# Sorting edges with one-hot matmuls: a fifth of each permutation goes through indirect DMA writes

**Trace summary.** One profiled execution on the slowest core, in us unless ns is written; L12 is line 12 of the kernel. 1 busy time (PEld: TensorE's weight loads), 2 busy tenths in 40 slices (PEclk: granted clock), 3 DMA queues, 4 the chain that ended last, 5 costly groups with the idle time before them and its releaser, 6 DMA issues.

```text
span 1228.6 us, 15656 instructions
## 1 busy us (share of the span) xinstructions
PE 1077.8 (88%) x4911; PEld 801.5 (65%) x4911; DVE 1036.2 (84%) x1462; ACT 679.7 (55%) x1257; POOL 370.0 (30%) x379
## 2 busy tenths in 40 slices
PE   4979889677776762899999998899999999999998
PEld 2569447565655551455555554798888889889896
DVE  8999999899999998999999998857677677664934
ACT  5600310277777753788888887676655664232320
POOL 2000000477777772666666660000012000000000
PEclk9989889877778865899999999899999999999999
DMA  5000000377777782566676774200000120010002
GB/s 183 35 9 1 26 18 1 97 213 214 214 213 215 211 201 58 165 194 198 193 197 195 199 183 103 87 1 26 1 18 26 59 69 18 1 43 1 1 1 85
DMA packets 41861, 122.06 MB, mean 99 GB/s; under 512 B 6772, under 2 KB 7054, under 8 KB 41780
## 3 DMA queue, kind: packets, MB, share of 16 engines
q0 software_dynamic: 28160, 93.74, 27.9%
q1 hardware_dynamic: 13620, 27.30, 6.6%
HBM read 115.79 MB, written 5.22 MB: 98 GB/s over the span
## 4 chain that ended last, share of the span: by engine, by line
PE 50%; ACT 24%; DVE 15%; issue 4%; DMA 3%; POOL 2%; ACTq 2%; SPq 0%; DVEq 0%
PE bank L813 11%; PE bank L773 9%; PE bank L759 8%; ACT counts L999 8%; PE bank L829 7%; PE bank L616 7%; ACT hot L886 4%; PE bank L667 4%; ACT arena L884 4%; ACT bank L972 3%; DMA arena<-left_table,arena 3%; POOL arena L534 2%; DVE counts L1214 2%; ACT hot_t L962 2%; ACT arena L957 2%
## 5 line engine op out<-in xcount | busy, mean ns | idle before, releaser
L534 POOL DMA_INDIRECT arena<-left_table,arena x352 | 348.5, 990 | 382.7 <-DVE arena L1414 219.0
L721 PE MATMUL bank<-arena,hot 128*128 128x512 f32 x352 | 177.4, 620 | 4.0 <-DVE den_parts L1533 4.0
L667 PE MATMUL bank<-xr_hi,hot_t 128*128 x176 | 99.2, 564 | 64.3 <-ACT bank L972 64.3
L813 PE MATMUL bank<-counts_r,ns 128*128 128x512 f32 (+2 forms) x720 | 137.1, 349 | 0.0
L813 PEld LDWEIGHTS bank<-counts_r,ns 128*128 128x128 f32 x720 | 125.6, 188 | 10.4
L999 ACT ACTIVATE counts<-bank 128x1280 f32 x88 | 108.9, 1238 | 34.0 <-issue 22.6
L1443 DVE SCALAR_TENSOR_TENSOR arena<-bank,arena 128x1024 f32<-128x1024 f32 x88 | 107.7, 1224 | 7.6 <-PE bank L667 4.8
L732 PE MATMUL bank<-arena 128*128 128x512 bf16 x528 | 112.1, 348 | 0.5 <-ACT counts L999 0.5
L616 PE MATMUL bank<-arena 125*125 125x160 f16 (+1 forms) x640 | 99.9, 332 | 12.4 <-DVE arena L1272 12.4
L1445 DVE TENSOR_REDUCE arena<-arena 128x16 f32<-128x1024 f32 x88 | 107.4, 1220 | 3.0
L1529 DVE TENSOR_TENSOR arena<-arena 128x1024 f32<-128x1024 f32 x88 | 107.1, 1217 | 0.0
(11 more groups left out here) (243 smaller groups left out, 2150.4 us busy)
## 6 DMA issues: line engine op xcount, KB each, us to landing
arena<-left_table,arena POOLq DMA_INDIRECT x352, 3.8
arena<-in_x_dram SPq DMA_DIRECT2D x18, 256.0 KB, 4.7
arena<-in_L_gnn_W_dram SPq DMA_DIRECT2D x8, 512.0 KB, 5.7
arena<-in_L_gnn_W_dram SPq DMA_DIRECT2D x2, 1536.0 KB, 10.6
arena<-in_L_gnn_W_dram SPq DMA_DIRECT2D x3, 1024.0 KB, 5.3
left_table<-arena SPq DMA_DIRECT2D x10, 260.0 KB, 2.1
out_dram<-state SPq DMA_DIRECT2D x9, 256.0 KB
arena<-in_L_gnn_Wl_dram SPq DMA_DIRECT2D x1, 1024.0 KB, 9.3
```

The source lines that it names most:

```text
L534: g.indirect_dma_start(out=gathered[n % DEPTH][:, i, :], out_offset=None, in_=left_table, in_offset=bass.IndirectOffsetOnAxis(ap=src_of[:, ...
L667: ins_ = t.matmul(bank[:, 2 * (n % ZRING) + i, :], mine, part[:, bass.ds(at, 1), :].rearrange("p b n -> p (b n)"), start=False, stop=(part ...
L721: t.matmul(bank[:, psum, :], as_float(hot[c % 4]), w[:, i, :], start=(i == 0), stop=(i == 1))
L813: ins_ = t.matmul(bank[:, SUM_BANKS[part][k], 0:n], lhs, rhs, start=(s == 0 and half == 0), stop=(s == NB - 1 and half == 1))
```

**Starting point.**

| | before |
|---|---|
| median of 3 runs | 1232.05 us (1230.88 to 1233.2) |
| profiled execution | 1230.68 us, span 1228.6 us, granted clock 0.924 |
| PE busy | 1077.8 us (88%) |
| DVE busy | 1036.2 us (84%) |
| ACT busy | 679.7 us (55%) |
| POOL busy | 370.0 us (30%) |
| line 616 (`pick`), PE | 640 matmuls, 99.9 us busy |
| line 534 (gathers), POOL | 352 indirect transfers, 348.5 us busy |

**Computes.**

```python
# attention over the edges (src, dst)
xl = (x @ Wl).reshape(-1, HEADS, C)
xr = (x @ Wr).reshape(-1, HEADS, C)
h = jax.nn.leaky_relu(xl[src] + xr[dst], NEG_SLOPE)
e = jnp.einsum('ehc,hc->eh', h, att)
...
denom = jax.ops.segment_sum(ex, dst, num_segments=N_NODES)
...
out = jax.ops.segment_sum(msg, dst, num_segments=N_NODES)
...
# in each of the three convolutions
agg = jax.ops.segment_sum(msg, dst, num_segments=n)
```

**Modification.** The last 32 of the 160 columns (`HOT`, `SHARE` = 32) leave the one-hot matmuls, so each pass has 8 batches. In their place VectorE packs the `dst` and `src` of these columns as pairs (`moving`) and their new places as integers (`place_i`); GpSimd issues 32 indirect transfers a pass, each writing 125 pairs of 8 bytes to their places in a DRAM table; SyncE loads the whole table back, and VectorE adds it to the PSUM banks when it evicts them. GpSimd zeroes a tile at the start and SyncE writes the two tables from it. In `sync` the load back of the first pass stands between the stores of the first five left tiles and those of the rest.

```diff
+    SHARE = 2 * BATCH
-    BATCHES = EJ // BATCH
+    BATCHES = (EJ - SHARE) // BATCH
+    HOT = slice(EJ - SHARE, EJ)
...
+            s.wait_ge(zeros_ready.sem, 1)
+            for table, n in zip(moved, (EP, P)):
+                s.dma_start(table..., back[0:n, ...]).then_inc(d_zeros, 16)
...
+            def load_back(nth, n):
+                s.wait_ge(d_zeros, 32)
+                s.wait_ge(d_moved[nth], 16 * SHARE)
+                s.dma_start(back[0:n, ...], moved[nth]...).then_inc(d_back[nth], 16)
+            store_tiles(0, SPLIT_FIRST)
+            load_back(0, EP)
+            store_tiles(SPLIT_FIRST, NB)
+            load_back(1, P)
...
+            g.memset(back, 0.0).then_inc(*zeros_ready.up())
...
+            def scatter(nth):
+                g.wait_ge(d_zeros, 32)
+                g.wait_ge(moves_ready.sem, 2 * nth + 2)
+                for j in range(SHARE):
+                    g.indirect_dma_start(out=moved[nth], out_offset=bass.IndirectOffsetOnAxis(ap=place_i[R0, j:j + 1], axis=0),
+                                         in_=moving[R0, j, :], in_offset=None).then_inc(d_moved[nth], 16)
+            scatter(0)
+            scatter(1)
...
-                for j in range(EJ):
+                for j in range(EJ - SHARE):
...
+            def move_last(nth):
+                if nth:
+                    v.wait_ge(d_back[0], 16)
+                v.tensor_copy(moving.rearrange("p j w -> p w j")[R0], halves[R0, :, HOT]).then_inc(*moves_ready.up())
+                if nth:
+                    v.scalar_tensor_tensor(place_i[R0, :], place_lo[R0, HOT], float(NC), place_hi[R0, HOT], ALU.mult, ALU.add).then_inc(*moves_ready.up())
+                else:
+                    v.tensor_copy(place_i[R0, :], place[R0, HOT]).then_inc(*moves_ready.up())
...
             place_edges(LOW, EJ)
+            v.wait_ge(*vo.now())
+            move_last(0)
             hot_batches(0, EP, EJ, place_hi, place_lo)
             beside_pick(0, SPLIT_FIRST)
             v.wait_ge(picked.sem, BATCHES)
-            v.tensor_copy(digit_i[R0, :], bank[R0, 6, 0:EJ]).then_inc(*vo.up())
+            v.wait_ge(d_back[0], 16)
+            v.tensor_tensor(digit_i[R0, :], bank[R0, 6, 0:EJ], back[R0, 0:EJ, 0], ALU.add).then_inc(*vo.up())
...
             place_edges(HIGH, P)
+            v.wait_ge(*vo.now())
+            move_last(1)
             hot_batches(1, P, NC, place_lo, place_hi)
             beside_pick(SPLIT_FIRST, NB)
             v.wait_ge(picked.sem, 2 * BATCHES)
-            v.tensor_copy(src_of[:, :], bank[:, 7, 0:NC]).then_inc(*vo.up())
+            v.wait_ge(d_back[1], 16)
+            v.tensor_tensor(src_of[:, :], bank[:, 7, 0:NC], back[:, :, 1], ALU.add).then_inc(*vo.up())
...
```

More of the change, by code:

```diff
@@ L92, in build @@
     DIGITS_BY_VECTOR = LOW // 2
-    assert NB == 10 and E == EP * EJ and EJ % BATCH == 0 and N <= 2048 and N < PACK and SG * SK == NC and NP % LOW == 0
+    assert NB == 10 and E == EP * EJ and (EJ - SHARE) % BATCH == 0 and N <= 2048 and N < PACK and SG * SK == NC and NP % LOW == 0
     with ExitStack() as ctx:
@@ L103, in build @@
         left_table = nc.dram_tensor("left_table", (NP, TW), F32, kind="Internal").ap()
+        moved = [nc.dram_tensor(f"moved{i}", (n, 2), F32, kind="Internal").ap() for i, n in enumerate((EP * EJ, P * NC))]
         bank = ctx.enter_context(nc.psum_tensor("bank", [P, 8, 512], F32))
@@ L211, in build @@
         place, quotient = sort.take(EJ), sort.take(EJ)
-        place_hi, place_lo, src_half, dst_half = [sort.take(EJ, dt=FP16) for _ in range(4)]
+        place_hi, place_lo = [sort.take(EJ, dt=FP16) for _ in range(2)]
+        halves = sort.take(2, EJ, dt=FP16)
+        dst_half, src_half = halves[:, 0, :], halves[:, 1, :]
+        place_i, moving, back = sort.take(SHARE, dt=I32), sort.take(SHARE, 2), sort.take(NC, 2)
         iota_four = sort.take(max(NC, EJ), QUARTET, dt=FP16)
@@ L373, in build @@
         d_w, d_bias, d_w1 = [sem("w_left_in"), sem("w_right_in")], sem("bias_in"), sem("w1_in")
+        d_zeros, d_moved, d_back = sem("zeros_out"), [sem(f"moved{i}_out") for i in range(2)], [sem(f"back{i}_in") for i in range(2)]
         d_tile = [sem(f"tile{i}_out") for i in range(2)]
         d_gather = [sem(f"left{i}_in") for i in range(DEPTH)]
-        d_again = [sem(f"again{i}_in") for i in range(DEPTH)]
         d_w2 = [sem(f"w2_{i}_in") for i in range(len(W2_PARTS) - 1)]
@@ L379, in build @@
         d_affine = [sem(f"affine{i}_in") for i in range(LAYERS)]
-        vo, ao, to, go = count("vector_order"), count("scalar_order"), count("tensor_order"), count("gpsimd_order")
+        vo, ao, go = count("vector_order"), count("scalar_order"), count("gpsimd_order")
         padded, constants, digits_low, digits_high, eps_ready = count("pad_zero"), count("constants"), count("digits_low"), count("digits_high"), count("eps_ready")
@@ L386, in build @@
         digit_counts, digit_starts, base_ready, block_sums = count("digit_counts"), count("digit_starts"), count("base_ready"), count("block_sums")
-        hot_once, hot_columns, hot_src, batch_hot, picked = count("hot_once"), count("hot_columns"), count("hot_src"), count("batch_hot"), count("picked")
+        zeros_ready, moves_ready = count("zeros_ready"), count("moves_ready")
+        hot_once, hot_src, batch_hot, picked = count("hot_once"), count("hot_src"), count("batch_hot"), count("picked")
         x_averaged, x_rooted, x_scaled = ([count(f"{name}_{nth}") for nth in ("first", "second")] for name in ("x_averaged", "x_rooted", "x_scaled"))
@@ L436, in sync @@
                 load_x(t)
+            s.wait_ge(zeros_ready.sem, 1)
+            for table, n in zip(moved, (EP, P)):
+                s.dma_start(table.rearrange("(p c) w -> p (c w)", p=n), back[0:n, 0:table.shape[0] // n, :].rearrange("p c w -> p (c w)")).then_inc(d_zeros, 16)
             for name, at, n in vector_rows:
@@ L447, in sync, with store_tiles @@
             s.dma_start(b2[:, :], spread(ins["L0_gnn_b2"])).then_inc(d_bias, 16)
-            for b in range(NB):
-                s.wait_ge(tile_ready.sem, 2 * b + 1)
-                s.dma_start(left_table[b * P:(b + 1) * P, :], tile[b % 2]).then_inc(d_tile[b % 2], 16)
+            def store_tiles(first, end):
+                for b in range(first, end):
+                    s.wait_ge(tile_ready.sem, 2 * b + 1)
+                    s.dma_start(left_table[b * P:(b + 1) * P, :], tile[b % 2]).then_inc(d_tile[b % 2], 16)
+            def load_back(nth, n):
+                s.wait_ge(d_zeros, 32)
+                s.wait_ge(d_moved[nth], 16 * SHARE)
+                s.dma_start(back[0:n, 0:moved[nth].shape[0] // n, :].rearrange("p c w -> p (c w)"), moved[nth].rearrange("(p c) w -> p (c w)", p=n)).then_inc(d_back[nth], 16)
+            store_tiles(0, SPLIT_FIRST)
+            load_back(0, EP)
+            store_tiles(SPLIT_FIRST, NB)
+            load_back(1, P)
             w1_rows = w_view(ins["L0_gnn_W1"])
@@ L529, in gpsimd, with gather @@
                    allow_small_or_imprecise_dtypes=True).then_inc(*digits_high.up())
-            def gather(landed, n):
+            def scatter(nth):
+                g.wait_ge(d_zeros, 32)
+                g.wait_ge(moves_ready.sem, 2 * nth + 2)
+                for j in range(SHARE):
+                    g.indirect_dma_start(out=moved[nth], out_offset=bass.IndirectOffsetOnAxis(ap=place_i[R0, j:j + 1], axis=0), in_=moving[R0, j, :],
+                                         in_offset=None).then_inc(d_moved[nth], 16)
+            scatter(0)
+            scatter(1)
+            def gather(n):
                 for i in range(2):
@@ L534, in gather @@
                     g.indirect_dma_start(out=gathered[n % DEPTH][:, i, :], out_offset=None, in_=left_table,
-                                         in_offset=bass.IndirectOffsetOnAxis(ap=src_of[:, c:c + 1], axis=0)).then_inc(landed[n % DEPTH], 16)
+                                         in_offset=bass.IndirectOffsetOnAxis(ap=src_of[:, c:c + 1], axis=0)).then_inc(d_gather[n % DEPTH], 16)
             g.wait_ge(slots_ready.sem, 1)
@@ L541, in gpsimd @@
                     g.wait_ge(sources_kept.sem, n - DEPTH + 1)
-                gather(d_gather, n)
+                gather(n)
             for n in range(NG):
@@ L547, in gpsimd @@
                     g.wait_ge(message.sem, n - DEPTH + 1)
-                gather(d_again, n)
+                gather(n)
             g.wait_ge(flag_ready.sem, 1)
@@ L616, in pick @@
                         ins_ = t.matmul(bank[0:out_rows, psum, 0:width], rows[R0, at[0], 0:out_rows, at[1]], pick_col[n % 2][R0, at[0], 0:width, at[1]],
-                                        start=(j == 0), stop=(j == EJ - 1))
+                                        start=(j == 0), stop=(j == EJ - SHARE - 1))
                     if j % BATCH == BATCH - 1:
@@ L1275, in hot_batches @@
                             v.wait_ge(picked.sem, n - 1)
```

(16 more changed lines are left out.)

**Effect.** Slower: a run takes 2.0% more time than it did.

| | before | after |
|---|---|---|
| median | 1231.68 us (8 runs) | 1256.76 us (8 runs, 1255.68 to 1257.88) |
| ratio, 95% interval | | 1.0204 [1.0193, 1.0215] |
| profiled execution | 1230.68 us, span 1228.6 us | 1258.35 us, span 1256.5 us |
| first pass, from its first one-hot operation to the eviction (VectorE reads the sums out of PSUM) | 66.19 to 120.86: 54.67 us | 69.34 to 138.35: 69.01 us |
| second pass, the same | 167.04 to 225.33: 58.29 us | 185.17 to 252.05: 66.88 us |

The change makes the kernel 2.0% slower. The spans differ by 27.9 us, which the marks of the table share out: the first pass begins 3.15 us later, is 14.34 longer, the stretch between the passes takes 0.64 more, the second pass 8.59 more, and all that follows 1.2.

The account below looks back on a forecast made before the run. TensorE and VectorE together were taken to bound the sorting passes; with the change, held transfers would end them, at 67 us against 54.6 and 70 against 58.3. That adds 12 and 12 us, about 1256; predicted 1255 us, range 1220 to 1276.

Parts of the forecast that it names:

- Dropping two batches a pass takes away 9.6 and 10.4 us: Sorting passes, bound by TensorE and VectorE: two batches fewer save 9.6 and 10.4 us, if nothing else ends later.
- A transfer that begins inside a two-input operation waits for its end: GpSimd's transfers beside VectorE's one-hot operations: admitted only when the running operation ends, as a gather of 1.98 us was.
- About 2.45 us a transfer beside the batches, 18 out when VectorE is done: First pass: two transfers per batch, about 2.45 us each, so some 18 out after VectorE's 45 us.
- The rest at 1.25 us: First pass, after VectorE's operations end: the other 14 transfers take 17.5 us at 1.25 us each.
- 5 us from the last transfer to the table's return: End of a pass: landing and loading back the table take some 5 us, estimated from left-table stores landing in 2.1.
- 12 us longer in each pass: Both sorting passes: 67 us against 54.6 in the first, 70 against 58.3 in the second, +12 us each.
- Nothing lost outside the passes: Rest of the kernel: the forecast sum holds only the two passes' +12 and +12 us, with no term outside them.
- The rival: Both passes: transfers not held by VectorE's 16-bit operations run at 1.25 us, hide behind matmuls, about 1214 us; faster 0.25.

**Why the prediction was right, and where its steps were off.**

The prediction was 1255 us, slower by about 23; measured were 1256.76, slower by 25.1. The main cause is the one that it named: each sorting pass ends no longer on its matmuls but on a train of 32 indirect transfers, and these are held up by VectorE's one-hot operations, which read both inputs from SBUF. Four measurements carry that. With the transfers and loads left out, and a fifth of each permutation lost with them, the kernel took 1214.69 us. With half as many transfers it took 1222.84, and none of them was in the chain of waits. With the same 32 transfers a pass, but VectorE's one-hot operations cut into halves, it took 1245.16: the transfers beside them followed each other at 1.74 us instead of 2.25. With these operations cut into quarters and a short gap after every four, it took 1233.94: in its profiled execution the hold was nearly gone (64 transfers of at most 1.55 us, where the mean had been 1.65 and the longest 2.56), and 22.8 of the 25.1 us were gone in the median.

Step by step:

- *Dropping two batches a pass takes away 9.6 and 10.4 us.* Right: without the transfers the passes were 9.8 and 10.4 us shorter.
- *A transfer that begins inside a two-input operation waits for its end.* Right for the operations as they are: a transfer that began at 72.10 us, inside an operation that ended at 73.06, was done 1.07 us after that, and so was the next one after the operation that it met. The Trainium skill, "SBUF — State Buffer", section "SBUF: two separate sides", calls the port pair that VectorE and GpSimd share an exclusive lock, which a VectorE instruction with two SBUF inputs keeps from a GpSimd instruction that reads SBUF until it has finished; the transfers read their places from SBUF, and these rows agree. Its section "Who interferes with whom" tells of a probe in which `tensor_tensor` did not stall a DMA; here 19 of the first 20 transfers of the first pass were lengthened, and the measurement decides. As a general rule the step is too simple: with quarter operations one transfer of each pass waited 39.6 and 38.4 us, through more than a hundred ends, and the kernel took 1312.39 us. That it takes two inputs to hold a transfer is not shown either: no run tried other operations, and a row of the kernel before, shown in the last section, has one with a single tensor input that did it.
- *About 2.45 us a transfer beside the batches, 18 out when VectorE is done.* Somewhat too slow: 2.25 and 2.16 us, and 20 and 22 out.
- *The rest at 1.25 us.* Too fast. That pitch came from gathers (0.94 us and 0.31 between). A transfer that writes 125 pairs of 8 bytes kept GpSimd 1.19 us with VectorE idle, a pitch of 1.49. The 12 that were left took 17.9 us; the prediction had 14 of them in 17.5, so two misses offset each other here.
- *5 us from the last transfer to the table's return.* Right for the first pass, too long for the second: from the end of the last transfer to the operation that adds the table it took 5.4 us (132.97 to 138.35) and 3.8 (248.21 to 252.05). Counted from the start of the last transfer, it took 2.61 us to land in both, and the load 3.77 and 2.26.
- *12 us longer in each pass.* 14.3 and 8.6. (The terms given for the first pass add up to 67.5 us, put down as 67; for the 70 of the second none are given.) In the first pass the 1.1 us until the first transfer had been put at nothing; in the second more transfers were out early and the table came back sooner. The sum of the two, 23 for 24, is close because the misses offset each other, which is luck.
- *Nothing lost outside the passes.* Missed: the profile shows 5 us there, 3.15 of them ahead of the first pass. The stores of zeros put off the load of the left weights, and VectorE waited 2.36 us for it. With the stores issued later that wait was gone, but the median fell by only 1.0 us, within the intervals; without the scatter, and with half of it, the loss outside the passes comes to 2.5 and 0.8 us (the median less what the passes of its profile gained).
- *The rival: transfers that are not held run at 1.25 us, hide behind the matmuls, and give 1214 us.* The transfers were held; but by an estimate from the rows this would have failed even without any hold. At 1.49 us, 31 steps take 46.2 us; with 1.1 until the first, 2.6 to land and 3.8 to load, a first pass takes about 54 us, as long as the 54.7 it took before. For the second the same sum, with 1.0 and 2.3, gives about 52 us where it took 58.3. So some 7 us of the 20 would be left, less what is lost outside the passes. No run measured that: with the gaps VectorE itself became slower. A time of 1214 us, which the stated range from 1220 left out, is about what leaving the transfers out gave.

So hold and number work together, and the hold is the larger part. At 1.49 us each, 32 transfers would last 47.7 us; the trains as they ran, with the 0.30 us behind the last transfer, lasted 62.8 and 62.4, so the hold made them some 15 us longer each, about 30 us in all, against the 20 that the matmuls gave. Of these 30 the kernel with quarters and gaps got 22.8 back, net of what it cost VectorE: a batch took it 6.3 us for 4.9, and in the profiled execution VectorE did not wait for the table in either pass. With 16 transfers a pass the train fits behind the nine batches that are left, hold and all, and that kernel was 0.7% faster than before the change.

What stays open: why a transfer meets the end of a 1.2 us or a 0.6 us operation and gets in, while in a stream of 0.4 us operations it sometimes does and sometimes is shut out until a gap; whether the passes with quarters and gaps ended in the timed runs as in the profiled one; and why a write of 8-byte pairs keeps GpSimd 0.24 us longer than a gather of rows.

**What to carry to other kernels.**

Work given to an idle engine is worth what its train costs beside the busy ones: multiply the number of instructions by their pitch, taken from a place in the trace where the same neighbours run, add landing and return, and compare with the stretch that is to hide it. Here an indirect transfer that started under a VectorE operation with two SBUF inputs waited for it, so such a train is planned with the held pitch, or VectorE's stream is given short operations and real gaps, at VectorE's cost; short operations without the gaps were the slowest kernel of all. A train that ends a pass is shortened first in number: of the kernels that moved every edge only the one with half of it became faster than before, and the one that let all of it through came back to the old time.

**What the runs showed of the hardware.**

- A dense stream of two-input VectorE operations of 0.4 us, each starting before the one ahead of it ended, shut a GpSimd transfer out for 39.6 and 38.4 us. A wait for completion after every fourth, which left gaps of 0.03 to 0.11 us in VectorE's stream, ended that: no transfer over 1.55 us.
- An operation with one tensor input held a transfer too. In the kernel before, a gather began inside a `TENSOR_SCALAR` that ended at 237.47 us and was done 0.98 us after that, in 1.42 us where undisturbed ones took 0.94 or 0.95:

```profile
236.52 0.95 DVE L1427 TENSOR_SCALAR counts<-counts 128x1408 bf16<-128x1408 f32 x1
237.03 1.42 POOL L534 DMA_INDIRECT arena<-left_table,arena  x1 [0.30 <-issue]
```

- The hold goes one way. VectorE's operations kept their length beside the transfers: those of 2000 elements a partition took 1.18 to 1.20 us after, 1.19 to 1.20 before.
- TensorE's granted clock fell where the second pass left it idle, and was lower in the stage behind. Before, TensorE was busy from 205 to 225 us, to the end of that pass, at a granted clock of 1.00 (2.4 GHz). After, it had nothing to do from 236 to 252 us, while the train ended, and the clock was 0.50 (1.2 GHz) then and until 270 us. The 45 us after the second pass's eviction, before and after (window, us, busy of PE, PEld, DVE, ACT, POOL, granted clock, DMA share, GB/s):

```profile
225.30:270.00 44.70, 28.16 (x129) 22.90 (x130) 39.74 (x45) 27.25 (x44) 31.94 (x32) 0.77 0.66 182
```

```profile
252.00:297.00 45.00, 31.82 (x127) 25.04 (x127) 38.99 (x44) 25.80 (x43) 32.21 (x33) 0.63 0.66 182
```

The clock is 0.63 for 0.77, and PE is busy 31.82 us for 28.16 with nearly as many matmuls on record; the chain of waits of this stretch runs over TensorE and ScalarE after, where it ran over the gathers before. Even so the same 182 GB/s were moved in both, and everything from the second eviction to the end took only 1.2 us more.
